# Prefetched loads, a VectorE reciprocal square root and a reordered residual in the output stage of an attention + recurrent-FFN kernel

**Trace summary.** The page is one execution under the profiler, slowest core; times in us unless marked ns, Lnnn a source line. Parts: engine busy times, 40 slices in busy tenths (PEclk is TensorE's granted clock), DMA queues, the critical chain, the costliest instruction groups (busy, mean ns, idle before and its releaser), DMA issues.

```text
span 6859.7 us, 84620 instructions; the slowest of 8 cores (6837.5 to 6859.7 us)
## 1 busy us (share of the span) xinstructions
PE 4667.5 (68%) x31769; PEld 2967.3 (43%) x31972; DVE 2088.4 (30%) x3778; ACT 1470.1 (21%) x2697; POOL 562.1 (8%) x431
## 2 busy tenths in 40 slices
PE   4876868778686877868687686877333259997222
PEld 2544444444444444444454444444111158885110
DVE  2242322324333232423324232232222333332222
ACT  1213141221313122141321314122000122221111
POOL 3010010101001010110101001010000100000222
PEclk8887868788787877868788786878555579998666
DMA  5010110101101010110101011010222310001222
GB/s 105 1 59 28 31 59 1 59 1 59 47 13 59 1 59 8 52 59 1 59 1 59 26 34 59 1 59 1 71 68 71 127 70 14 14 14 34 88 92 84
DMA packets 95067, 299.12 MB, mean 44 GB/s; under 512 B 14800, under 2 KB 14800, under 8 KB 94672
## 3 DMA queue, kind: packets, MB, share of 16 engines
q1 hardware_dynamic: 90000, 285.30, 12.7%
q0 software_dynamic: 4672, 8.39, 0.8%
HBM read 268.49 MB, written 33.55 MB: 44 GB/s over the span
## 4 chain that ended last, share of the span: by engine, by line
PE 58%; DVE 11%; DMA 9%; ACT 8%; issue 8%; POOL 5%; SPq 1%; ACTq 0%; DVEq 0%; POOLq 0%
PE PA L390 13%; PE PB L407 13%; PE PB L722 5%; PE PB L468 5%; PE PB L711 4%; ACT ex L504 3%; PE PB L433 3%; PE PA L484 3%; PE PA L269 2%; PE PA L601 2%; PE PB L796 2%; DMA xt<-xm 2%; DVE of L536 2%; POOL x_ L260 1%; DMA xt<-xg 1%
## 5 line engine op out<-in xcount | busy, mean ns | idle before, releaser
L504 ACT ACTIVATE ex<-PA 128x1024 bf16<-128x1024 f32 (+15 forms) x1024 | 623.2, 623 | 2683.3 <-PE PA L494 2641.5
L390 PE MATMUL PA<-lnf,wk_sb 128*128 128x512 bf16 x4000 | 911.5, 389 | 46.6 <-ACT of L280 42.4
L407 PE MATMUL PB<-wv_sb,lnf 128*128 128x512 bf16 x4016 | 882.5, 379 | 4.2
L390 PEld LDWEIGHTS PA<-lnf,wk_sb 128*128 128x128 bf16 x4096 | 408.1, 100 | 548.5 <-issue 89.3
L468 PE MATMUL PB<-ex,va 128*65 128x256 bf16 (+15 forms) x4096 | 486.8, 244 | 205.9 <-ACT ex L504 128.2
L407 PEld LDWEIGHTS PB<-wv_sb,lnf 128*128 128x128 bf16 x4096 | 400.8, 98 | 483.3
L397 DVE CAST kf<-PA 128x512 bf16<-128x512 f32 x512 | 354.2, 692 | 686.0 <-PE PA L390 686.0
L484 PE MATMUL PA<-qf,kf 128*128 128x256 bf16 (+15 forms) x4096 | 513.4, 255 | 21.7 <-DVE qf L444 21.7
L415 DVE CAST va<-PB 128x1024 bf16<-128x1024 f32 x256 | 314.1, 1227 | 578.5 <-PE PB L407 578.5
L529 DVE CAST rb<-PB 64x1024 bf16<-64x1024 f32 x64 | 77.9, 1217 | 1161.6 <-PE PB L522 1161.6
L796 PE MATMUL PB<-wv_sb,va 128*128 128x512 bf16 x502 | 148.0, 463 | 404.0 <-DMA va<-ln2s 400.5
(11 more groups left out here) (107 smaller groups left out, 5383.6 us busy)
## 6 DMA issues: line engine op xcount, KB each, us to landing
xt<-xg SPq DMA_DIRECT2D x128, 512.0 KB, 4.4
xt<-xm SPq DMA_DIRECT2D x96, 512.0 KB, 4.5
ex<-xg SPq DMA_DIRECT2D x64, 512.0 KB, 4.7
of<-xg SPq DMA_DIRECT2D x64, 512.0 KB, 4.4
va<-alns SPq DMA_DIRECT2D x64, 256.0 KB, 4.6
va<-ln2s SPq DMA_DIRECT2D x32, 512.0 KB, 4.1
alns<-ex SPq DMA_DIRECT2D x32, 256.0 KB, 2.0
ln2s<-va SPq DMA_DIRECT2D x16, 512.0 KB, 2.9
```

What stands on the lines that cost most here:

```text
L390: P.op("tensor", lambda t, dmc=dmc, hp=hp, g4=g4, po=po: t.matmul(PA[:, po:po + 512], wk[:, 1024 * dmc + 128 * hp: 1024 * dmc + 128 * (hp ...
L407: P.op("tensor", lambda t, dmc=dmc, kt=kt, hf=hf, po=po: t.matmul(PB[:, po + 512 * hf: po + 512 * (hf + 1)], lnf[:, 2048 * dmc + 128 * kt: ...
L504: P.op("scalar", lambda s, vs=vs, slot=slot, idx=idx: s.activation(sub3(ex, 1024 * (idx % 2) + vs, [256, 4], [1, 256 - vs]), sub3(PA, slot ...
```

**Timings so far.**

| what | before |
|---|---|
| time, median of 3 runs | 7004.31 us (6868.41 to 7066.55) |
| profiled execution, time | 6861.23 us |
| profiled execution, span of the slowest core | 6859.7 us |
| TensorE matmul busy | 4667.5 us, 68% of the span |
| VectorE busy | 2088.4 us, 30% |
| ScalarE busy | 1470.1 us, 21% |
| GpSimd busy | 562.1 us, 8% |
| 6500 to 6600 us, inside the last stage: TensorE / VectorE / ScalarE / GpSimd busy | 28.2 / 24.7 / 16.6 / 23.6 us of 100 |

**Computes.**

```python
x = x + layernorm(attention(layernorm(x)))          # (16, 2048, 1024) f32, causal
def ffn(z):                                         # z = layernorm(x)
    c = in_c
    for zt in z:                                    # 16 steps
        f = sigmoid(zt @ wf.T + c @ uf.T + bf)
        i = sigmoid(zt @ wi.T + c @ ui.T + bi)
        g = tanh(zt @ wc.T + c @ uc.T + bc)
        c = f * c + i * g
    return tanh(z @ wo.T + c @ uo.T + bo)
x = x + layernorm(ffn(layernorm(x)))                # layernorm: (h - mean) / sqrt(var + 1e-5)
```

**Modification.** Three things change in the last stage. The load of ln2s for step t+1 is issued at the beginning of step t, and the loads of alt and xt move ahead of the layer norm. The reciprocal square root is computed on VectorE by an integer first guess and two Newton steps, in place of Ln and Exp on ScalarE. GpSimd adds alt into xt ahead of time, one addition a half, and VectorE adds the sum to the scaled half, where GpSimd made two additions on the scaled half.

```diff
@@ -106,6 +106,8 @@
     B["mv"] = [E(nc.sbuf_tensor(f"mv{i}", [128, 2], F32)) for i in range(4)]
     B["nm"] = [E(nc.sbuf_tensor(f"nm{i}", [128, 1], F32)) for i in range(4)]
     B["rs"] = [E(nc.sbuf_tensor(f"rs{i}", [128, 1], F32)) for i in range(4)]
+    B["sq1"] = [E(nc.sbuf_tensor(f"sq1_{i}", [128, 1], F32)) for i in range(4)]
+    B["sq2"] = [E(nc.sbuf_tensor(f"sq2_{i}", [128, 1], F32)) for i in range(4)]
     B["eps"] = E(nc.sbuf_tensor("eps", [128, 1], F32))
     B["xt"] = [E(nc.sbuf_tensor(f"xt{i}", [128, 1024], F32)) for i in range(2)]
     B["lt"] = E(nc.sbuf_tensor("lt", [128, 1024], F32))
@@ -220,6 +222,54 @@
     P.wait("scalar", "se")
     P.op("scalar", lambda s: s.activation(rs[:], rs[:], AF.Exp, scale=-0.5),
          inc="ve_rs")
+    return nm, rs
+
+
+I32 = mybir.dt.int32
+RSQRT_K = 0x5f3759df
+
+
+def emit_small_ln_dve(P, B, par, src_fn, width=1024):
+    bnb, mv, nm, rs = B["bnb"][par], B["mv"][par], B["nm"][par], B["rs"][par]
+    q1, q2 = B["sq1"][par], B["sq2"][par]
+    q1i = q1.ap().bitcast(I32)
+    q2i = q2.ap().bitcast(I32)
+
+    def stats(v):
+        src = src_fn()
+        nh = width // 512
+        for i in range(nh - 1):
+            v.bn_stats(bnb[:, 6 * i:6 * (i + 1)], src[:, 512 * i:512 * (i + 1)])
+        i = nh - 1
+        return v.bn_stats(bnb[:, 6 * i:6 * (i + 1)],
+                          src[:, 512 * i:512 * (i + 1)])
+    P.op("vector", stats, inc="ve")
+    P.wait("vector", "ve")
+    P.op("vector", lambda v: v.bn_aggr(mv[:], bnb[:, 0:6 * (width // 512)]),
+         inc="ve")
+    P.wait("vector", "ve")
+    P.op("vector", lambda v: v.tensor_scalar(nm[:], mv[:, 0:1], -1.0, None,
+                                             ALU.mult), inc="ve")
+    P.op("vector", lambda v: v.tensor_single_scalar(
+        q1[:], mv[:, 1:2], EPS, ALU.add), inc="ve")
+    P.wait("vector", "ve")
+    P.op("vector", lambda v: v.tensor_single_scalar(
+        q2i, q1i, 1, ALU.arith_shift_right), inc="ve")
+    P.wait("vector", "ve")
+    P.op("vector", lambda v: v.tensor_scalar(
+        q2i, q2i, -1, RSQRT_K, ALU.mult, ALU.add), inc="ve")
+    for it in range(2):
+        dst = q2 if it == 0 else rs
+        P.wait("vector", "ve")
+        P.op("vector", lambda v: v.tensor_mul(rs[:], q1[:], q2[:]), inc="ve")
+        P.wait("vector", "ve")
+        P.op("vector", lambda v: v.tensor_mul(rs[:], rs[:], q2[:]), inc="ve")
+        P.wait("vector", "ve")
+        P.op("vector", lambda v: v.tensor_scalar(
+            rs[:], rs[:], -0.5, 1.5, ALU.mult, ALU.add), inc="ve")
+        P.wait("vector", "ve")
+        P.op("vector", lambda v, dst=dst: v.tensor_mul(dst[:], q2[:], rs[:]),
+             inc="ve" if it == 0 else "ve_rs")
     return nm, rs
 
 
@@ -781,12 +831,17 @@
     PAap = B["PA"].ap()
     hhs = [PAap[:, 0:1024], PAap[:, 1024:2048]]
     oos = [B["oo"], B["x1"].ap()[:, 0:1024]]
+    l2base = [P.v("ldl2_0"), P.v("ldl2_1")]
+    P.dma("sync", lambda sy: sy.dma_start(
+        out=B["l2"][0][:], in_=cfg["ln2_dram"][0]), inc="ldl2_0")
     for t in range(NT):
         par = t % 2
-        P.wait("sync", "te_xwo", max(P.v("te_xwo") - 2, 0))
-        P.dma("sync", lambda sy, t=t, par=par: sy.dma_start(
-            out=B["l2"][par][:], in_=cfg["ln2_dram"][t]), inc=f"ldl2_{par}")
-        P.wait("tensor", f"ldl2_{par}")
+        if t + 1 < NT:
+            P.wait("sync", "te_xwo", max(P.v("te_xwo") - 2, 0))
+            P.dma("sync", lambda sy, t=t: sy.dma_start(
+                out=B["l2"][(t + 1) % 2][:], in_=cfg["ln2_dram"][t + 1]),
+                inc=f"ldl2_{(t + 1) % 2}")
+        P.wait("tensor", f"ldl2_{par}", l2base[par] + 16 * (t // 2 + 1))
         for st in range(2):
             po = 1024 * st
             P.wait("tensor", "se_h", max(P.v("se_h") - (1 - st), 0))
@@ -813,33 +868,36 @@
             P.wait("scalar", "ve_ph", P.v("ve_ph") - (1 - st))
             P.op("scalar", lambda s, po=po, st=st: s.activation(
                 hhs[st], PB[:, po:po + 1024], AF.Tanh), inc="se_h")
-        nmrs = []
         for st in range(2):
-            P.wait("vector", "se_h", P.v("se_h") - (1 - st))
-            nmrs.append(emit_small_ln(P, B, st,
-                                      lambda st=st: hhs[st]))
-        for st in range(2):
-            nm, rs = nmrs[st]
-            P.wait("sync", "gp_o", max(P.v("gp_o") - 1, 0))
+            P.wait("sync", "ve_o", max(P.v("ve_o") - (1 - st), 0))
             P.dma("sync", lambda sy, t=t, st=st: sy.dma_start(
                 out=B["alt"][st][:], in_=cfg["aln_src"](t, 128 * st)),
                 inc=f"ldo{st}")
             P.dma("sync", lambda sy, t=t, st=st: sy.dma_start(
                 out=B["xt"][st][:], in_=xm[t, 128 * st:128 * (st + 1), :]),
                 inc=f"ldo{st}")
+        nmrs = []
+        for st in range(2):
+            P.wait("vector", "se_h", P.v("se_h") - (1 - st))
+            nmrs.append(emit_small_ln_dve(P, B, st,
+                                          lambda st=st: hhs[st]))
+        for st in range(2):
+            P.wait("gpsimd", f"ldo{st}")
+            P.wait("gpsimd", "ve_o", max(P.v("ve_o") - (1 - st), 0))
+            P.op("gpsimd", lambda g, st=st: g.tensor_add(
+                B["xt"][st][:], B["xt"][st][:], B["alt"][st][:]),
+                inc="gp_ax")
+        for st in range(2):
+            nm, rs = nmrs[st]
             P.wait("vector", f"st_y{st}")
-            P.wait("vector", "ve_rs", P.v("ve_rs") - (1 - st))
             P.op("vector", lambda v, nm=nm, rs=rs, st=st: v.tensor_scalar(
                 oos[st][:], hhs[st], nm[:, 0:1], rs[:, 0:1],
                 ALU.add, ALU.mult), inc="ve_oc")
-            P.wait("gpsimd", "ve_oc")
-            P.wait("gpsimd", f"ldo{st}")
-            P.op("gpsimd", lambda g, st=st: g.tensor_add(
-                oos[st][:], oos[st][:], B["alt"][st][:]), inc="gp_oc")
-            P.wait("gpsimd", "gp_oc")
-            P.op("gpsimd", lambda g, st=st: g.tensor_add(
-                oos[st][:], oos[st][:], B["xt"][st][:]), inc="gp_o")
-            P.wait("sync", "gp_o")
+            P.wait("vector", "ve_oc")
+            P.wait("vector", "gp_ax", P.v("gp_ax") - (1 - st))
+            P.op("vector", lambda v, st=st: v.tensor_add(
+                oos[st][:], oos[st][:], B["xt"][st][:]), inc="ve_o")
+            P.wait("sync", "ve_o")
             P.dma("sync", lambda sy, t=t, st=st: sy.dma_start(
                 out=cfg["y"][t, 128 * st:128 * (st + 1), :], in_=oos[st][:]),
                 inc=f"st_y{st}")
```

**After the run.** The edit saved 4.1% of the run time.

The kernel became faster. All runs after have a median of 6595.87 us, all runs of before one of 6942.84 us. In some executions of every kernel the cores of one die, or of both, ran at a lower clock and took longer; these are left out of every comparison that follows, as are the four cores of such a die in the profile of one experiment. The ratio of the times after to those before is then 0.9594, with a 95% interval of 0.9571 to 0.9618: 4.1% less. The profiled execution took 6592.07 us.

The account below looks back on a forecast made before the run. VectorE's operations in series were taken to bound the last stage: sixteen steps of 17 us and about 16 us to fill and drain make 288 us, 275 less than 563, so 6585 us from 6861; range 6540 to 6740.

Parts of the forecast that it names:

- Loads, matmuls and GpSimd's additions leave the path, and VectorE's list remains: Last stage: exposed loads of 4.3 to 4.5 us, 8.7 us of matmuls and GpSimd's additions leave; VectorE's operations remain in series.
- TensorE was to start a step when the last step's Tanh was done: Last stage: matmuls may start after the previous step's Tanh, so their 8.7 us also run beside VectorE.
- A step of 17 us, and 275 us saved: Last stage: VectorE's step sums to about 17 us; the stage takes 288 us, 275 us less than 563.
- The whole time of 6585 us: Whole kernel: predicted 6585 us from the profiled execution's 6861; chance of faster by over 2% 0.93.
- A half's layer norm: VectorE's step: statistics 1.6 us a half, then twelve narrow operations a half at 0.15 us plus about 0.05 gap.
- The 1 to 1.5 us that the prediction had added for waits: VectorE's step in the last stage: waits between its operations, 1 to 1.5 us of about 17.
- GpSimd keeps two additions, off the path: Last stage: GpSimd, with four additions before, keeps two of 2.1 us, off the path.
- ScalarE keeps only Tanh: Last stage: ScalarE's switch between the tables of Tanh and Ln/Exp, on the way before, goes; no separate size given.
- The other loop, about 12 us and hidden: Last stage: issue and load 6 to 7 us, two GpSimd additions 4.2, one VectorE addition 1.2; hidden.
- The way to no gain: Last stage: loads over twice as long, GpSimd and VectorE slowing each other, 27 us a step, about 6730 us; within 2% 0.05.

**Why the prediction was right.**

**The main cause.** Steps of the last stage, the 16 steps that make the output, had stood one behind another and now overlap, and the load of ln2s (a step's input, the stored second layer norm) one step ahead is what lets them. That load alone, put into the kernel before, cut the last stage from 574 to 368.5 us (6648 and 6654 us in all). Taken out of the kernel after, it brought the stage from 316 back to 486 us (6768 us in all). It is thus worth 170 to 205 of the 258 us that the stage lost; the lower figure is net of 36 us by which GpSimd's additions had stretched operations of VectorE (told below), and which left with it. The load itself lasts 4.3 us in the median of before; the rest of its worth is that the matmuls no longer start behind the last store of the step before, so they run beside VectorE, and VectorE beside GpSimd and the transfers.

**Loads, matmuls and GpSimd's additions leave the path, and VectorE's list remains.** This step of the prediction was right, but for the stretch told below. In the chain of waits after, a step is VectorE's operations alone. After the first step VectorE waited neither for matmuls nor for a transfer, and it was busy for 83 us of 100. In one detail it went otherwise: TensorE was to start a step when the last step's Tanh was done, but it waited for the load of ln2s, 9.2 us in the step looked at. That cost nothing, since the matmuls still ended 4.8 us before VectorE used them.

**A step of 17 us, and 275 us saved.** The mechanism held and the size was off: a step took 19.0 us, and the stage lost 258 us. The whole time of 6585 us came as near to the measured 6592.07 as it did partly by luck: 11 us of the gain lie ahead of the stage, where the code is the same. Two terms of the step were too small. A half's layer norm was put at 4.0 us (1.6 for statistics and 2.4 for the narrow operations); undisturbed it took 4.5 us (6453.44 to 6457.94), mainly because the narrow operations, most of them dependent on the one before, follow one another at up to 0.26 us, not 0.20. The second term was left out: multiplications of one element a partition stood still while GpSimd added, 2.3 us a step. With 2.4 for VectorE's two additions to the matmuls' result (the tile cuo), 9.0 for the two halves, 2.3 for the stretch and 5.3 for scaling and residual the sum is 19.0. The 1 to 1.5 us that the prediction had added for waits do not appear as a term of their own; they made up for part of the two terms.

**GpSimd keeps two additions, off the path.** This was the step that failed. No semaphore made VectorE wait for them where it mattered, and they were done 3 us before their sum was taken up, yet they lengthened the path by 2.3 us a step. With the same multiplications written with one tensor and a scalar operand, no multiplication was stretched and the stage fell from 316 to 291 us.

**ScalarE keeps only Tanh.** The prediction listed the table switches among what the step waits for. Two switches of 1.283 us a step did leave. But the reciprocal square root that replaced them went to the engine that now sets the step. With Ln and Exp put back on ScalarE and all else kept, the stage took 258.5 us and the kernel 6542 and 6557 us: this part of the change costs 57 us, and 33 us where no multiplication is stretched (291 us against 258.5). The Trainium skill, page ScalarE activation tables: per-element evaluation and per-set limits, section What a function is on this engine, puts two functions of different sets one table load of 1283 ns apart; the trace agrees (1283 ns mean).

**The other loop, about 12 us and hidden.** This is the loop from the last addition through issue and load, GpSimd's additions and the residual back to the last addition. Hidden it was, but the price was low: with Ln and Exp back on ScalarE this loop set the step, at 16.0 us. In the step looked at there, issue and load took 8.7 us where 6 to 7 were put (from the end of the last addition at 6411.50 to 6420.17), and the scaling and addition of the second half, 2.6 us, were not counted.

**The way to no gain.** The prediction's bad case was loads of more than twice the length together with GpSimd and VectorE slowing each other, 27 us a step. The loads of xt did take longer to land, 6.3 us against 4.9 in the median of the stage, but their sum was still early. The second half of that case happened, at 2.3 us a step.

**The parts in one line.** In the last stage: 574 us before, 368.5 with the prefetch alone, 258.5 with the early loads and the residual on VectorE as well, 316 with the reciprocal square root on VectorE on top. How the 110 us of the second step divide between the earlier loads and the moved addition was not tried.

**What to carry to other kernels.**

When the profile shows an idle machine with one load at the head of every step, what that load is worth is not its own length but everything that starts behind it: here 170 to 205 us for 16 loads of 4.3 us. Once the overlap is there, ask again which engine sets the step: work that was cheap on an idle VectorE became the longest item when VectorE turned into the bottleneck, and ScalarE, with two table loads a step, was the better place for it. An engine counts as off the path only when, besides the semaphores that wait for it, the operations that run beside it on other engines have been looked at: here 2.3 us a step were lost without any semaphore.

**What the runs showed of the hardware.**

A VectorE operation that reads two tensors from SBUF stood still while a GpSimd addition that had begun before it ran, and ended with that addition or ran its course after it. One element a partition took 1.98 us and ended at 6444.17 us, with GpSimd's addition over at 6444.15; 1024 elements a partition took 3.06 us instead of 1.23. An operation on one tensor with a scalar operand from SBUF, in the same place, took its usual 0.21 us, and the statistics, which read one tensor from PSUM, kept their 0.68 to 0.70 us beside GpSimd. The Trainium skill, page SBUF — State Buffer, section SBUF: two separate sides, states such a rule: the port pair that VectorE shares with GpSimd is locked for a whole instruction by whoever comes first, and VectorE needs it for two inputs in SBUF. These traces agree for the order that they show, GpSimd first.

On one element a partition the form of the operands shows in the time: 0.144 to 0.154 us with constants, 0.160 us with two tensors, 0.214 us with a scalar operand read from SBUF.
